# A decoder layer on eight cores: the input loaded turned, query weights on ScalarE's queue, self-attention scores four heads at a time

## The edit

- The host gives x a second time, turned and laid out as the kernel's split wants it (xT). The kernel loads it in two halves into the buffer of x, splits it from there, and no longer turns x on TensorE. x itself is loaded by rows into the same buffer later, behind the load of the first value weights.
- The first three of four pieces of the query weights are loaded from ScalarE's own DMA queue; the fourth and everything else stay on SyncE's. The fifth load (first key weights of the cross-attention) comes in four pieces with a semaphore each.
- The scores of four heads are one step (S for each fourth head), which waits until all four banks are read out.
- In the order of work: S moves to the last head of each four, turns and exponentials are placed by the head's place in its four, the low parts of context pieces 2 and 3 move from GpSimd to VectorE, and the splits of key and value weights and some steps of the cross-attention (heads 1 and 5) are moved. Warm-up matmuls at the start go from 13 to 6 groups.

```diff
--- before.py
+++ after.py
-AHEAD, LAG = 2, 2
+LAG = 2
...
-START_BUSY = (7, 13)
+START_BUSY = (7, 6)
...
+IN_PIECES = SLOTS + 1
+ON_SCALAR = 3
...
-    order = [("VP", 0)] + [("S", j) for j in range(0, QUAD, 2)] + [("VP", i) for i in range(1, KT)]
+    order = [("VP", 0)] + [("S", 0)] + [("VP", i) for i in range(1, KT)]
     order += [("CH", i) for i in range(KT)]
-    order += [("WS", (LOADS.index(("K", 0)), 0)), ("E", 0), ("E", 1), ("WS", (LOADS.index(("K", 0)), 1)), ("E", 2), ("E", 3),
-              ("CL", 0), ("CL", 1), ("VB", 0), ("CL", 2), ("CL", 3), ("S", QUAD), ("T", 0), ("T", 1)]
+    order += [("E", 0), ("E", 1), ("WS", (LOADS.index(("K", 0)), 0)), ("E", 2), ("WS", (LOADS.index(("K", 0)), 1)), ("E", 3),
+              ("CL", 0), ("CL", 1), ("VB", 0), ("S", QUAD), ("T", 0), ("T", 1)]
...
-    transposed, made, halves, attended = {11: 0, 15: 1, 21: 2, 25: 3}, [], [], []
-    values_split = (8, 10, 12, 16)
+    transposed, made, halves, attended = {11: 0, 15: 1, 20: 2, 25: 3}, [], [], []
+    values_split = (8, 10, 12, 13)
...
-        if j < 4 * QUAD + 2 or j >= 4 * QUAD and j % 2 == 0:
+        place = j % QUAD
+        if j < 4 * QUAD + 2 or place >= 2:
             u, k = parts.pop(0)
             order.append(("part", (u, k)))
             unit_done = u if k == KT - 1 else None
-        order.append(("E", j))
         if j in (4, 5):
             order.append(("WS", (LOADS.index(("K", 0)), j - 2)))
+        if place < 3:
+            order.append(("E", j))
+        if place == 2:
+            order.append(("E", j + 1))
+        if j in (4, 5):
+            order.append(("CL", j - 2))
         elif j == 6:
             order.append(("XB", 0))
         order += attended_before + [half for half in halves_before if half[0] == "KL"]
-        order.append(("T", j - LAG))
-        if j < SA_HEADS - AHEAD and j % 2 == 0:
-            order.append(("S", j + AHEAD))
-        order += [("KR", u) for u in before] + [half for half in halves_before if half[0] == "VL"]
+        if place == 3 and j + 1 < SA_HEADS:
+            order.append(("S", j + 1))
+        order += [("T", t) for t in ([j - LAG], [j - LAG], [], [j - LAG - 1, j - LAG])[place]]
+        order += [("KR", u) for u in before] + [half for half in halves_before if half[0] != "KL"]
         if j in transposed:
...
+            if h == first + 1:
+                steps = [("TT", (h, 0)), ("TT", (h, 1)), output, ("QT", h // 2 + 1), ("TT", (h, 2)), ("OO", (h, 0)), ("XS", (h + 1, 0)),
+                         ("RT", h), ("XE", (h + 1, 0)), ("OO", (h, 1)), ("XS", (h + 1, 1)), ("XR", (h + 1, 0))]
+                steps += [("WS", (SECOND_VALUES, i)) for i in {1: (2, 3)}.get(h, ())]
+                steps += [("XE", (h + 1, 1)), ("OO", (h, 2)), ("XR", (h + 1, 1)), ("OT", h)]
+                if GH <= h < GH + KT - 1:
+                    steps.append(("PB", h - GH + 1))
+                order.extend(steps)
+                continue
...
         def staged_in(eng, l, i=None):
 
-            if l < SLOTS:
-                eng.wait_ge(chunk_in[l][i], 16)
+            slot, turn = l % SLOTS, l // SLOTS
+            if l < IN_PIECES:
+                eng.wait_ge(chunk_in[slot][i], 16 * (turn + 1))
             else:
-                eng.wait_ge(slot_in[l % SLOTS], 16 * (l // SLOTS))
+                eng.wait_ge(slot_in[slot], 16 * (turn - (slot < IN_PIECES - SLOTS)))
...
-                if l == CONTEXT:
-                    eng.wait_ge(c_los, 2)
-                    eng.wait_ge(lo_vector, KT * n + 2)
-                elif n < ON_VECTOR:
+                if n < ON_VECTOR:
...
+            def turned_input(j):
+                sp.dma_start(x[:, j, :].rearrange("p (k t) -> p k t", k=2), d["xT"][:, 2 * j:2 * j + 2, :]).then_inc(xT_in[j], 16)
+
             for j in range(TT):
-                sp.dma_start(x[:, j, :], d["x"][tokens(j), :]).then_inc(x_in[j], 16)
+                turned_input(j)
             for l, (what, h) in enumerate(LOADS):
                 if l >= SLOTS:
                     consumed(sp, l - SLOTS)
+                if l >= IN_PIECES:
                     sp.dma_start(staged[:, l % SLOTS], views[what](h)).then_inc(slot_in[l % SLOTS], 16)
                 else:
-                    for i in range(KT):
-                        sp.dma_start(staged[:, l, i, :], views[what](h)[:, i, :]).then_inc(chunk_in[l][i], 16)
-                        if l == 0 and i == 1:
+                    for i in range(ON_SCALAR if l == 0 else 0, KT):
+                        sp.dma_start(staged[:, l % SLOTS, i, :], views[what](h)[:, i, :]).then_inc(chunk_in[l % SLOTS][i], 16)
+                        if l == 0 and i == KT - 1:
...
+                    sp.wait_ge(xt_lo, TT)
+                    sp.dma_start(x[:], d["x"].rearrange("(j p) n -> p j n", p=P)).then_inc(x_in, 16)
...
-                elif what == "CL" and a >= 2:
-                    pool.wait_ge(c_his, a + 1)
-                    nc.gpsimd.tensor_tensor(cT_lo[:, a, :], staged[:, CONTEXT, a, :], f32(cT_hi[:, a, :]), ALU.subtract)\
-                        .then_inc(c_los, 1)
...
+            for i in range(ON_SCALAR):
+                act.dma_start(staged[:, 0, i, :], d["w_attn"][i * P:(i + 1) * P, 0:D]).then_inc(chunk_in[0][i], 16)
...
-            for j in range(TT):
-                act.wait_ge(xt_ps, j + 1)
-                nc.scalar.activation(xT_hi[:, :, tokens(j)], in_chunks(bank[:, j, :]), ACT.Copy).then_inc(xt_hi, 1)
             for l in range(2):
                 for i in range(KT):
+                    if l == 0 and i < TT:
+                        act.wait_ge(xT_in[i], 16)
+                        nc.scalar.activation(xT_hi[:, 2 * i:2 * i + 2, :], x[:, i, :].rearrange("p (k t) -> p k t", k=2), ACT.Copy)\
+                            .then_inc(xt_hi, 1)
                     split_hi(l, i)
...
+                    if l == 0 and i < TT:
+                        dve.wait_ge(xt_hi, i + 1)
+                        nc.vector.tensor_tensor(xT_lo[:, 2 * i:2 * i + 2, :], x[:, i, :].rearrange("p (k t) -> p k t", k=2),
+                                                f32(xT_hi[:, 2 * i:2 * i + 2, :]), ALU.subtract).then_inc(xt_lo, 1)
                     split_lo(l, i)
...
-                pe.wait_ge(x_in[j], 16)
-                for i in range(KT):
-                    last = nc.tensor.transpose(bank[:, j, tokens(i)], x[:, j, tokens(i)], ident[:])
-                last.then_inc(xt_ps, 1)
             keep_busy(5, ident[:], START_BUSY[1])
 
-            pe.wait_ge(xt_lo, TT)
             for i in range(KT):
+                pe.wait_ge(xt_lo, i // 2 + 1)
...
-                c, i = divmod(j, QUAD)
-                m, odds = divmod(c, 2)
+                m, odds = divmod(j // QUAD, 2)
                 if j == 0:
                     pe.wait_ge(q_firsts, KT)
                     pe.wait_ge(q_los, KT)
                     pe.wait_ge(kb_made, KT)
                 elif j >= QUAD:
-                    pe.wait_ge(s_out, j - QUAD + 2)
+                    pe.wait_ge(s_out, j)
                 pe.wait_ge(kt_los, 2 * (m + 1))
                 pe.wait_ge(k_firsts, 2 * (m + 1))
                 keys_hi, keys_lo = kT[odds]
-                both = [(n, slice(32 * n, 32 * (n + 1))) for n in (i, i + 1)]
-                for n, r in both:
+                four = [(n, slice(32 * n, 32 * (n + 1))) for n in range(QUAD)]
+                for n, r in four:
                     nc.tensor.matmul(bank[:, n, 0:P], q_first[r, m, :], k_first[odds][r, m, :], start=True, stop=True)
                 for q, keys, start, stop in ((q_hi, keys_hi, True, False), (q_hi, keys_lo, False, False), (q_lo, keys_hi, False, True)):
-                    for n, r in both:
+                    for n, r in four:
...
+                    for n, r in four:
                         last = nc.tensor.matmul(bank[:, n, P:3 * P], q[r, m, :], keys[r, m, :], start=start, stop=stop)
```

More of the change, by code:

```diff
@@ L121, in order_of_work @@
             halves.append(("KL", transposed[j]))
-        if unit_done is not None:
+        if unit_done is not None and UNITS[unit_done][1] == "K":
             order.append(("KV", unit_done))
[L124 to L127, removed]
+            made = [unit_done]
+        elif unit_done is not None:
+            halves += [("KV", unit_done), ("VL", unit_done)]
         if j >= 2 * QUAD and j % (2 * QUAD) == 1:
@@ L153, in attend @@
             summed = [("QS", h // 2 + 1)] if h % 2 == 0 and h + 2 < KVH else []
-            turned = ("QT", h // 2 + 1) if h % 2 == 0 and h + 2 < KVH else None
+            turned = ("QT", h // 2 + 1) if h == 2 else None
             output = ("W", h - 1) if h > first else None
+            if h == first + 1:
[7 more added lines that the diff above has]
+                continue
             steps = [products[0]]
@@ L158, in attend @@
             steps += [("XE", (h + 1, 0))] * more + summed + [("XS", (h + 1, 1)), ("XR", (h + 1, 0))] * more
-            steps += [("WS", (SECOND_VALUES, i)) for i in {1: (2, 3)}.get(h, ())]
```

(16 more changed lines are left out.)

## The program it belongs to

```python
x = layernorm(x + attn(x))            # 32 heads of 16, causal, ALiBi
x = layernorm(x + xattn(x, ctx))      # 32 query heads, 8 key/value heads of 128, keys = ctx (512) + x (256)
x = layernorm(x + ffn(x))             # per head: gelu(t @ up) @ down, columns permuted

# attn, x is [2, 256, 512]
q, k, v = split(x @ w_attn + b_attn)                       # w_attn 512 x 1536
scores = (q k^T) / 16 + slope_h * (pos_k - pos_q), masked where pos_k > pos_q
out = softmax(scores) v                                    # then @ w_proj + b_proj
```

## Baseline

| what | value |
|---|---|
| time, median of 3 | 255.14 us |
| the profiled execution: its time, span of its slowest core (core 3) | 255.09 us, 253.2 us |
| TensorE busy (matmul) of core 3 | 235.1 us, 93% |
| VectorE, ScalarE, GpSimd busy | 136.1, 130.1, 89.1 us |
| first product of the queries starts | 9.57 us |
| 0 to 7 us: DMA engines busy; 7 to 14 us | 0.62; 0.98 |
| 20 to 30 us: VectorE busy, DMA engines busy | 9.89 us of 10, 1.00 |
| 30 to 40 us: TensorE busy, granted clock | 8.18 us of 10, 0.77 |
| 40 to 60 us: TensorE, VectorE, ScalarE busy | 19.85, 15.15, 15.87 us of 20 |
| 60 to 80 us: TensorE, VectorE, ScalarE busy | 17.61, 15.22, 14.00 us of 20 |
| one row of the key unit's passes (128x512), clock full, clock lowered | 0.39 us, 0.63 us |

### One profiled run, no edit

One profiled execution on the slowest core, in us unless ns is written; L12 is line 12 of the kernel. 1 busy time (PEld: TensorE's weight loads), 2 busy tenths in 40 slices (PEclk: granted clock), 3 DMA queues, 4 the chain that ended last, 5 costly groups with the idle time before them and its releaser, 6 DMA issues.

```text
span 253.2 us, 4494 instructions; the slowest of 8 cores (248.9 to 253.2 us)
## 1 busy us (share of the span) xinstructions
PE 235.1 (93%) x1569; PEld 176.5 (70%) x1569; DVE 136.1 (54%) x380; ACT 130.1 (51%) x318; POOL 89.1 (35%) x116
## 2 busy tenths in 40 slices
PE   7899979999888999999979999999999996999991
PEld 7798657786666665658568476788887576777770
DVE  2689945688797436545467173233333564463322
ACT  3599765699685411265577173233434464465220
POOL 5006591755120001268035230303354447533000
PEclk9999986999999999999999999999999999999997
DMA  5999958000500002227590599700000669000000
GB/s 135 298 202 328 284 176 248 5 0 1 168 3 3 0 1 80 88 31 300 171 323 5 129 296 304 269 3 0 0 3 0 125 140 341 20 0 4 0 3 21
DMA packets 17714, 28.55 MB, mean 113 GB/s; under 512 B 3598, under 2 KB 4252, under 8 KB 17692
## 3 DMA queue, kind: packets, MB, share of 16 engines
q1 hardware_dynamic: 17612, 28.19, 38.1%
q10 hardware_dynamic: 80, 0.07, 0.1%
HBM read 28.12 MB, written 0.13 MB: 112 GB/s over the span
## 4 chain that ended last, share of the span: by engine, by line
PE 58%; issue 12%; DVE 8%; POOL 7%; ACT 6%; DMA 5%; SPq 2%; POOLq 0%; ACTq 0%; DVEq 0%
PE bank L223 10%; PE bank L225 9%; PE bank L224 9%; PE bank L1235 5%; PE bank L1279 4%; PE bank L1243 3%; DMA staged<-in_w_attn 3%; PE bank L1212 3%; PE bank L1181 3%; PE bank L1149 3%; ACT s_self L668 2%; DMA perm_cols_i<-in_perm 2%; PE bank L1171 2%; DVE s_self L869 2%; SPq L480 1%
## 5 line engine op out<-in xcount | busy, mean ns | idle before, releaser
L668 ACT ACTIVATE s_self<-s_self,nm_self 128x128 f32<-128x128 f32 x64 | 28.4, 445 | 11.2 <-DVE nm_self L869 10.4
L578 POOL TENSOR_TENSOR k_inv<-k_ms,minus_half 128x4 f32<-128x4 f32 x12 | 12.1, 1011 | 51.8 <-DVE k_ms L905 51.5
L955 DVE TENSOR_REDUCE x_nm<-bank 128x1 f32<-128x768 f32 x16 | 15.3, 954 | 13.7 <-PE bank L1235 13.5
L743 ACT ACTIVATE pT_hi<-bank 128x512 fp32r<-128x512 f32 x24 | 13.6, 597 | 16.1 <-PE bank L1243 15.5
L975 DVE TENSOR_TENSOR pT_lo<-bank,pT_hi 128x512 fp32r<-128x512 f32 x24 | 15.8, 684 | 8.5 <-ACT pT_hi L743 7.7
L869 DVE CUSTOM_DVE_ANT_0 s_self<-bank,distance 128x128 f32<-128x128 f32 x64 | 19.7, 348 | 0.0
L1149 PE MATMUL bank<-ident,s_self 128*128 128x128 f32 x96 | 17.0, 287 | 2.4 <-DVE k_lo L914 1.4
L892 DVE COPY pT_self<-bank 128x384 f32<-128x384 f32 x24 | 13.2, 554 | 10.3 <-PE bank L1149 10.2
L1149 PEld LDWEIGHTS bank<-ident,s_self 128*128 128x128 f32 x96 | 12.3, 148 | 8.3 <-issue 2.4
L734 ACT ACTIVATE prob<-bank,x_nm 128x768 f32<-128x768 f32 x16 | 14.5, 904 | 5.5 <-DVE x_nm L955 5.4
L914 DVE SCALAR_TENSOR_TENSOR k_lo<-bank,norm_weights,k_hi 128x512 fp32r<-128x512 f32 x12 | 9.0, 751 | 14.4 <-ACT k_hi L705 14.3
(11 more groups left out here) (242 smaller groups left out, 642.0 us busy)
## 6 DMA issues: line engine op xcount, KB each, us to landing
staged<-in_Wq SPq DMA_DIRECT2D x8, 1024.0 KB, 8.1
staged<-in_Wo SPq DMA_DIRECT2D x8, 1024.0 KB, 8.6
staged<-in_w_attn SPq DMA_DIRECT2D x12, 256.0 KB, 7.6
staged<-in_Wk SPq DMA_DIRECT2D x2, 1024.0 KB, 10.1
staged<-in_Wv SPq DMA_DIRECT2D x2, 1024.0 KB, 10.7
staged<-in_ctxT SPq DMA_DIRECT2D x4, 256.0 KB, 12.0
staged<-in_w_proj SPq DMA_DIRECT2D x1, 1024.0 KB, 15.0
x_rows<-in_x SPq DMA_DIRECT2D x2, 256.0 KB, 2.9
```

Source lines behind the costliest of these rows:

```text
L668: nc.scalar.activation(s_sb[:, i, b:e], s_sb[:, i, b:e], ACT.Exp, bias=nm[:, c % 2, i, qt:qt + 1], scale=-1.0, accum_out=rsum[:, c % 4, i, ...
L955: nc.vector.tensor_reduce(xnm[:, n % 4:n % 4 + 1], bank[:, 2 * tt:2 * tt + 2, 0:HALF], AX.XY, ALU.min)\
```

## Measured

The kernel now needs 2.0% more time.

The changed kernel takes 259.52 us (median of 4 runs, 259.32 to 260.18) against 254.64 us for the kernel before (median of 4, one run more than above): the ratio is 1.020 with a 95% interval of 1.017 to 1.024. It is slower by 4.9 us.

The account below looks back on a forecast made before the run. The prediction took TensorE to bound the kernel from 23 to 92 us and the later stages. Its terms, 1.6 + 3 + 2.5 + 0.8 = 7.9 us, gave 247.2 us; it predicted 247.5 us, range 243 to 254 us.

Parts of the forecast that it names:

- Scores: Self-attention: four heads' scores issued together in seven later groups save 3.8 us, of which 2.5 us is counted.
- The stall of the key weights: TensorE stands 1.64 us while GpSimd makes context low parts before key weights; two subtractions on VectorE save 1.6 us.
- the clock behind it: After that stall the clock falls on one core; removing the dip regains about 3 of 4.3 us between cores.
- The start: Kernel start: no turn of x and a second queue begin the first product about 1.5 us earlier; 0.8 us counted.
- The cross-attention: Later stage: the moved steps there are counted as nothing.
- The way to the other side: Self-attention: seven groups wait about 1 us each for VectorE's last bank read, the clock falls, ending at 257 us.
- the 0.28: The chance given for a whole-kernel time within 2% of the kernel before.

## Looking back

### Why the prediction was wrong

The prediction was 247.5 us, faster; the change measured 259.52 us against 254.64 us, slower. The main cause is the place of two turns. In the changed order TensorE makes the scores of the next four heads first, and turns the probabilities of two heads of the present four only behind them. With only these two steps swapped the kernel took 253.65 us, 5.9 us less. A kernel in the old order with four heads at a step took 254.61 us, and 260.25 us, 5.6 us more, when the two turns were put behind the scores there; this also put one of the turns a head later. The scores wait for VectorE's read of the last bank, the turns wait behind the scores in TensorE's stream, and VectorE's copies of the turns stand ahead of its next reads. So first TensorE stands, then VectorE: 1.52 us and 1.43 us at one group of four. On core 0 TensorE waits for a bank ahead of three of the seven later groups, 3.8 us in all, and with the swap 0.6 us. Its idle time in the self-attention fell by the swap from 14.2 to 10.4 us (median of the cores), and the stage from 69.7 to 64.9 us.

The prediction's steps, one by one:

- **The new order inside the self-attention, not in the sum at all.** The prediction priced the step of four and the two moved subtractions, and gave the new places of turns and exponentials no term. This is the step that failed by the most: the place of two turns alone cost 5.9 us.
- **Scores, 2.5 us to be saved.** The prediction took 0.77 us for two heads and 1.00 us for four together, 3.8 us less work in seven groups, and counted 2.5 us of it. This step failed too. The work fell by more: a later group of four took 52.72 - 51.93 = 0.79 us, and at the full granted clock the stage had 53.0 instead of 57.8 us of TensorE's work, 4.8 us less, between two kernels that differ only in this. The time did not fall: that pair of kernels took 254.61 and 251.24 us, 3.4 us the other way, as idle time on core 0 rose by 7.6 us. Saved work on an engine was taken for saved time. Of the idle time only 0.8 us is the wait for the four banks; the rest is in waits for what the other engines make, and how the joined step brings them about is not shown. The Trainium skill, in TensorE: Matmul & The Clock Gate, under "Why this matters for your kernels", has matmuls in distinct groups of 32 rows run at once, which agrees with 0.79 us for four heads beside 0.77 us for two. The Trainium skill, in Perfetto Trace Analysis, under "Identifying Performance Opportunities", says that a gap repeated on the engine that should be full can mean too few buffers for the next tile; the trace agrees only for the 0.8 us of the banks.
- **The stall of the key weights, 1.6 us, and the clock behind it, 3 us.** GpSimd's 2.51 us of context subtractions left its path, but TensorE then waited for the same subtractions on VectorE, 1.8 us on core 0 against 1.4 us for GpSimd before. With them back on GpSimd the kernel took 258.88 us, not more than with them on VectorE (259.52 us). So nothing came of the 1.6 us. The 3 us of clock rested on one dip being removed; the mean clock of the slowest core was 0.981 before and 0.969 after. Of 40 slices of the span, the last left out, these cores had two below 9 tenths of the clock before (6 and 8) and six after (7 twice, 8 four times).
- **The start, 0.8 us.** Core 0 gained: its first scores came at 21.1 instead of 22.3 us. But the slowest core of the profile lost: its first product began at 9.83 us, its first scores at 24.6 us, where the latest core of before had 23.1 us. So the spread grew where the slowest core is the metric. It also varies: in the seven profiles that load the input in the new way the latest core has its first scores at 22.6 to 24.6 us. From the kernel with only the old self-attention, 3.7 us faster than the one before, less the 2.1 us of the cross-attention, the start is worth about 1.6 us by estimate, so this term was too small.
- **The cross-attention, counted as nothing.** It gained 2.1 us on nearly every core: its last stretch took 128.3 instead of 130.4 us, in every kernel with the moved steps. Before, TensorE stood for normalised query rows twice, 1.4 us each time. In the changed kernel that wait is gone, and 1.2 us for low parts of probabilities have come. The first lines of the waits from 110 us on, core 3 before and then core 1 after:

```profile
PE bank L1218 <- POOL q_rows L592: 2.8, 2, 1.4
PE bank L1235 <- DVE qT_lo L948: 1.4, 2, 0.7
```

```profile
PE bank L238 <- DVE pT_lo L993: 1.2, 2, 0.6
PE bank L1245 <- DVE qT_lo L966: 0.5, 2, 0.3
```

- **The way to the other side.** The prediction named the wait for VectorE's last bank, at 1 us for each of seven groups, and 257 us in all, a time that it did not add up and that lies outside its own range. It had the right wait but not the whole mechanism: this wait came to 3.8 us in three groups, less than it said, and to only 0.8 us with the turns ahead of the scores. What it lacked is the second wait, VectorE's for the turns behind the scores. The chance of 0.06 was for slower by over 2%. Measured was 1.9% in the medians and 1.7 to 2.4% as the interval of the ratio, so the outcome lies at the border between that and the 0.28.

The parts add up roughly: the start and the cross-attention gained 3.7 us, four at a step cost 3.4 us, the turns behind the scores 5.6 to 5.9 us; the sum is +5.3 to +5.6 us, and 4.9 us were measured. They were not all timed on one chip; the kernel before took 254.6 to 255.0 us beside them.

One outcome stays partly open: two heads at a step in the new order took 264.90 us, 5.4 us more than four. Its idle time is less (11.3 against 14.2 us in the stage) and its work more: 64.0 against 55.3 us on core 0. By estimate 4.8 us of that are the scores made two at a time, and the rest is about what the clock gives, 0.93 in the stage against 0.98. Why the clock was lower there is not shown.

### What to carry to other kernels

When two engines pass tiles to each other in both directions, write down for each of them what stands ahead of what in its stream, and look for a loop: a step that waits for the other's last tile should not stand ahead of work that the other needs to go on. Here swapping two such steps was worth 5.9 us. Work saved by joining small steps is not yet time saved: a step that takes all four banks at once had 4.8 us less work and cost 3.4 us. Judge a change to the loading by the latest core and not by the typical one.

### What the runs showed of the hardware

A subtraction on VectorE took longer when it met one on GpSimd. The low parts of the context are all of one shape, and most took 0.68 us. The longest took 1.80 us in the kernel before and 1.61 us in the changed one. Number of instructions and shortest, median and longest time in ns, core 1, first before, then after:

```profile
L801 DVE TENSOR_TENSOR cT_lo<-staged,cT_hi x2: 689/1242/1795, 26.1 to 26.7; 128x512 fp32r<-128x512 f32 x2
```

```profile
L819 DVE TENSOR_TENSOR cT_lo<-staged,cT_hi x4: 684/866/1609, 28.2 to 34.8; 128x512 fp32r<-128x512 f32 x4
```

The longest after, in the timeline of core 1:

```profile
34.53 1.29 POOL L548 TENSOR_TENSOR wk_lo<-staged,wk_hi 128x512 fp32r<-128x512 f32 x1 [1.26 <-ACT wk_hi L649]
...
34.76 1.61 DVE L819 TENSOR_TENSOR cT_lo<-staged,cT_hi 128x512 fp32r<-128x512 f32 x1
```

GpSimd's ends at 35.82 us and VectorE's 0.55 us later, at 36.37 us. So a subtraction that is moved from GpSimd to VectorE can cost up to 0.9 us more than its own time here. The Trainium skill, in SBUF — State Buffer, under "SBUF: two separate sides", says that VectorE with two operands in SBUF and a GpSimd instruction that reads SBUF exclude each other at a shared port pair. These rows agree, though no run here took GpSimd's work away.

The input landed later with the pieces of query weights on ScalarE's queue beside it. Its two halves of 256 KB landed on core 1 in 3.4 us from issue before (x by rows) and in 7.4 us after (turned). Over the eight cores it was 2.9 to 3.8 us before and 4.6 to 7.4 us after. Core 1, before and after:

```profile
x_rows<-in_x SPq DMA_DIRECT2D x2, 256.0 KB, 3.4
```

```profile
x_rows<-in_xT SPq DMA_DIRECT2D x2, 256.0 KB, 7.4
```

On that core TensorE then stood 3.0 us ahead of its first product and had a mean granted clock of 0.76 from 7 to 14 us, part of the stretch at the lower of its two levels (1.2 and 2.4 GHz). Before, with 13 groups of warm-up matmuls instead of 6, it was busy up to its first product at 9.10 us, and its clock in these 7 us was 1.00. The Trainium skill, in DMA: Bandwidth & Descriptors, under "Issuing engines are not separate DMA queues", says that transfers from different issuing engines run on the same 16 DMA engines and interleave, so that a second queue saves only issue time. The later input would fit that, but its layout changed too, and no experiment took the second queue or the fewer warm-ups away alone.
